# Second attention of two GAT layers: scores from the last head's unit and the other heads' sum, softmax under the last down-projection

## What was changed

Scores of the second attention are linear in its input, and the sum over heads is split: the part of heads 0 to 6 is evicted from the PSUM banks when it is complete (`part_sum`) and its row dots are taken; the part of head 7 is its ELU unit times the product of W2's last slice with `a_src2` and `a_dst2`. That product (`last_wa`, six chunks of 128 rows) is made by two row dots in each of heads 1 to 6, from slices loaded with extra DMAs. TensorE multiplies it with the unit in six steps (`last_source`) and spreads the rest on top (`last_spread`), and the softmax and turn run within the last down-projection. Loads of the second attention's vectors, the bias addition, the gate pair and its product, the low parts and the second weight chunk's halves move accordingly. The zeroing DMAs are interleaved with more weight loads, and the last key batch of each layer goes to the next boundary or feed-forward block. A few buffers are shared differently.

```diff
--- before.py
+++ after.py
...
                 load(n0 + 1, w1[:, 0:D])
                 clear(layer, 0, 1)
                 load(n0 + 2, w1[:, D:2 * D])
-                clear(layer, 1, 3)
+                clear(layer, 1, 2)
                 load(n0 + 3, w2[0:D, :])
+                clear(layer, 2, 3)
+                load(n0 + 4, w1[:, 2 * D:3 * D])
                 clear(layer, 3, 4)
-                with sp.Fori(0, HEADS - 2) as h:
+                load(n0 + 5, w2[D:2 * D, :])
+                with sp.Fori(1, HEADS - 2) as h:
                     load(h * 2 + (n0 + 4), w1[:, bass.ds((h + 2) * D, D)])
...
+                def last_source(k):
+                    if k % 2 == 0:
+                        pe.wait_ge(elu, (HEADS - 1 + HEADS * layer) * 3 + k // 2 + 1)
+                    mm(bank[7][:, 0:N], last_wa[:, 2 * k:2 * k + 1].to_broadcast([P, P]), neg_b[:, k, :], False, False, skip_group_check=True)
+                    for m in range(M):
+                        mm(bank[7][:, N + m:N + m + 1], neg_b[:, k, m * P:(m + 1) * P], last_wa[:, 2 * k + 1:2 * k + 2],
+                           False, k == K - 1, skip_group_check=True)
+                def last_spread():
+                    pe.wait_ge(scored, HEADS + 9 * layer + 1)
+                    for m in range(M):
+                        last = mm(bank[7][:, m * P:(m + 1) * P], scal[:, m:m + 1].to_broadcast([P, P]), ident[:, :],
+                                  False, True, skip_group_check=True)
+                    last.then_inc(src_row, 1)
                 def down_last(h, n):
 
-                    for _ in range(8):
-                        mm(bank[1][:, :], zero[:, 0:P], zero[:, :], False, False, skip_group_check=True)
+                    seed((7,))
+                    for k in range(4):
+                        last_source(k)
                     weights(n)
-                    for j in range(3):
-                        pe.wait_ge(hid_low, (h + HEADS * layer) * 3 + j + 1)
-                        if j == 1:
-                            continue
-                        for m, (b, c0_, c1, o) in SUMMED:
-                            for k in ((0, 1) if j == 0 else (2, 3, 4, 5)):
-                                last = mm3([(bank[b][:, c0_:c1], of_w(1)(k, o, o + c1 - c0_))],
-                                           part(hid_hi, hid_lo, slice(0, P), k, slice(m * P, (m + 1) * P)), False,
-                                           k == K - 1, skip_group_check=True)
-                            if j == 0:
-                                continue
-                            if b == 1:
-                                last.then_inc(w_used, 2)
-                            elif (b, m) != (2, 0):
-                                last.then_inc(sum_mm, 1)
+                    pe.wait_ge(h_kept, (HEADS + 9 * layer) * 4 + 4)
+                    def piece(i, ks):
+                        m, (b, c0_, c1, o) = SUMMED[i]
+                        for k in ks:
+                            last = mm3([(bank[b][:, c0_:c1], of_w(1)(k, o, o + c1 - c0_))],
+                                       part(hid_hi, hid_lo, slice(0, P), k, slice(m * P, (m + 1) * P)), False,
+                                       k == K - 1, skip_group_check=True)
+                        return last
+                    pe.wait_ge(hid_low, (h + HEADS * layer) * 3 + 1)
+                    piece(0, (0, 1))
+                    piece(1, (0, 1))
+                    for k in (4, 5):
+                        last_source(k)
+                    piece(2, (0, 1))
+                    last_spread()
+                    piece(3, (0, 1))
+                    pe.wait_ge(hid_low, (h + HEADS * layer) * 3 + 3)
+                    piece(0, (2, 3, 4, 5))
+                    piece(1, (2, 3, 4, 5)).then_inc(sum_mm, 1)
+                    piece(2, (2, 3, 4, 5)).then_inc(sum_mm, 1)
+                    piece(3, (2, 3))
+                    turn(HEADS + 9 * layer)
+                    piece(3, (4, 5)).then_inc(w_used, 2)
...
-                down_last(HEADS - 1, n0 + 2 * HEADS)
-                idle(4, 4)
-                spread(HEADS + 9 * layer)
                 if layer == 0:
                     pe.wait_ge(ld_gate, 16)
                     for k in range(K):
-                        pe.transpose(bank[4][:, k * 2 * NCLS:(k + 1) * 2 * NCLS], gp[:, k * P:(k + 1) * P], ident[0:2 * NCLS, 0:2 * NCLS])
+                        last = pe.transpose(bank[6][:, k * 2 * NCLS:(k + 1) * 2 * NCLS], gp[:, k * P:(k + 1) * P], ident[0:2 * NCLS, 0:2 * NCLS])
+                    last.then_inc(gp_turned, 1)
+                else:
+                    idle(6, 2)
+                down_last(HEADS - 1, n0 + 2 * HEADS)
+                pe.wait_ge(aT_low, HEADS + 9 * layer + 1)
+                for m in range(M):
+                    if layer == 0 and m == 1:
+                        pe.wait_ge(gp_low, 1)
+                    nodes(m, NODE_BANKS, [part(aT_hi, aT_lo, slice(0, P), sm, slice(m * P, (m + 1) * P)) for sm in range(M)],
+                          of_h, lambda sm: pe.wait_ge(last_low, 4 * layer + 3 + sm)).then_inc(att2_mm, 1)
+                if layer == 0:
                     pe.wait_ge(gp_diag, 1)
-                    mm(bank[4][0:NCLS, K * 2 * NCLS:(K + 1) * 2 * NCLS], ones[0:2 * NCLS, 0:NCLS], gdiag[:, :]).then_inc(gp_turned, 1)
-                idle(3, 18 if layer == 0 else 20)
-                pe.wait_ge(h_high, (HEADS + 9 * layer) * 4 + 4)
-                turn(HEADS + 9 * layer)
-                parts_kept(HEADS + 9 * layer)
-                for m in range(M):
-                    nodes(m, NODE_BANKS, [part(aT_hi, aT_lo, slice(0, P), sm, slice(m * P, (m + 1) * P)) for sm in range(M)],
-                          of_h).then_inc(att2_mm, 1)
+                    mm(bank[4][0:NCLS, 0:2 * NCLS], ones[0:2 * NCLS, 0:NCLS], gdiag[:, :]).then_inc(gp_turned, 1)
...
+            def load_last_w(layer, h):
+                act.dma_start(last_w[:, :], t[f"L{layer}_gnn_W2"][bass.ds((HEADS - 1) * D + (h - 1) * P, P), :]).then_inc(ld_last_w, 16)
...
+                        if last_head:
+                            act.wait_ge(w_used, c0 + 18)
+                            for m in range(M):
+                                for (b, c0_, c1, o) in SUM_BANKS[m]:
+                                    keep(part_sum[:, m, o:o + c1 - c0_], bank[b][:, c0_:c1], h_kept)
...
+                def sum_high(i):
+                    m, (b, c0_, c1, o) = SUMMED[i]
                     act.wait_ge(*((w_used, used(c0 + 17)) if b == 1 else (sum_mm, 2 * layer + max(i, 1))))
-                    for out, mark in ((h_sb, h_kept), (h_hi, h_high)):
-                        keep(out[:, m, o:o + c1 - c0_], bank[b][:, c0_:c1], mark)
+                    keep(h_hi[:, m, o:o + c1 - c0_], bank[b][:, c0_:c1], h_high)
+                u = HEADS + 9 * layer
                 if layer == 0:
                     act.wait_ge(gp_turned, 1)
                     keep(w_hi[:, 0, :, FFN0_COLS:FFN0_COLS + 2 * NCLS],
-                         bank[4][:, 0:K * 2 * NCLS].rearrange("p (k c) -> p k c", k=K), gp_high)
-                attend(HEADS + 9 * layer, after)
-                high_chunk(c0 + 19)
+                         bank[6][:, 0:K * 2 * NCLS].rearrange("p (k c) -> p k c", k=K), gp_high)
+                sum_high(0)
+                sum_high(1)
+                def third_and_after():
+                    after()
+                    sum_high(2)
+                attend(u, third_and_after)
+                sum_high(3)
+                high_chunk(c0 + 19, parts=(0,))
...
+            def last_scores(layer, ahead):
+                u = HEADS + 9 * layer
+                trash = scores_b[:, :, :, :].rearrange("p a m n -> p (a m n)")[:, 0:D]
+                def sum_low(i):
+                    m, (b, c0, c1, o) = SUMMED[i]
+                    dve.wait_ge(h_high, u * 4 + max(i + 1, 2))
+                    low_of(h_lo[:, m, o:o + c1 - c0], bank[b][:, c0:c1], h_hi[:, m, o:o + c1 - c0], last_low)
+                def first_pieces():
+                    sum_low(0)
+                    sum_low(1)
+                dve.wait_ge(h_kept, u * 4 + 4)
+                for j in range(2):
+                    for m in range(M):
+                        last = dot(trash, part_sum[:, m, :], last_a[:, j, :], scal[:, 2 * j + m:2 * j + m + 1])
+                        if (j, m) == (0, 1):
+                            last.then_inc(scored, 1)
+                            dve.wait_ge(scored, u + 1)
+                        else:
+                            step(last)
+                low_chunk(C_GAT[layer] + 18)
+                dve.wait_ge(src_row, u + 1)
+                step(tt(scal[:, 2:4], scal[:, 2:4], bank[7][:, N:N + M], add_))
+                softmax(u, layer, first_pieces)
+                sum_low(2)
+                ahead()
+                turned_low(u)
+                sum_low(3)
+            def last_weights(layer, h, j):
+                if j == 0:
```

(196 more changed lines are left out.)

## What the kernel has to compute

```python
def gat_conv(x, src, dst, W, a_src, a_dst, b, heads, out_ch):
    h = (x @ W).reshape(n, heads, out_ch)
    alpha_src = jnp.einsum('nhc,hc->nh', h, a_src)
    alpha_dst = jnp.einsum('nhc,hc->nh', h, a_dst)
    e = jax.nn.leaky_relu(alpha_src[src] + alpha_dst[dst], NEG_SLOPE)
    ... softmax of e over the edges of each dst -> alpha ...
    msg = h[src] * alpha[:, :, None]
    return segment_sum(msg, dst).reshape(n, heads * out_ch) + b
h = gat_conv(x, src, dst, W1, a_src1, a_dst1, b1, 8, D)     # D = 768, x is layer-normed
h = jax.nn.elu(h)
out = gat_conv(h, src, dst, W2, a_src2, a_dst2, b2, 1, D)   # W2: 6144 x 768
```

## The kernel as it stood

| | us |
|---|---|
| median of 3 runs | 1344.08 (1340.72 to 1344.81) |
| the profiled execution's own time | 1338.48 |
| its span in the trace | 1336.7 |
| TensorE (PE) busy | 1272.1 (95%) |
| VectorE (DVE) busy | 994.8 (74%) |
| ScalarE (ACT) busy | 643.2 (48%) |
| GpSimd (POOL) busy | 198.3 (15%) |
| chain that ended last | PE 79%, DVE 12%, ACT 3%, DMA 3%, issue 2% |

### One profiled run, no edit

The page is one execution under the profiler, slowest core; times in us unless marked ns, Lnnn a source line. Parts: engine busy times, 40 slices in busy tenths (PEclk is TensorE's granted clock), DMA queues, the critical chain, the costliest instruction groups (busy, mean ns, idle before and its releaser), DMA issues.

```text
span 1336.7 us, 20982 instructions
## 1 busy us (share of the span) xinstructions
PE 1272.1 (95%) x7760; PEld 1131.4 (85%) x7778; DVE 994.8 (74%) x1639; ACT 643.2 (48%) x835; POOL 198.3 (15%) x160
## 2 busy tenths in 40 slices
PE   6999999988899999988898999999999999999997
PEld 4788999965888999967677889888888988888886
DVE  6998888987798888986867666655666665566676
ACT  5666566545566566545345433333443333343342
POOL 0023443430024443430000000000000000000200
PEclk9999999999999999999999999999999999999999
DMA  9495666654445666544245444554444454443640
GB/s 336 161 269 174 180 208 201 176 145 125 147 172 173 186 208 195 182 117 143 87 166 184 177 157 168 190 186 162 157 157 159 185 185 177 157 157 142 203 119 31
DMA packets 103929, 227.40 MB, mean 170 GB/s; under 512 B 16759, under 2 KB 34999, under 8 KB 103889
## 3 DMA queue, kind: packets, MB, share of 16 engines
q1 hardware_dynamic: 72972, 192.43, 40.6%
q10 hardware_dynamic: 20980, 31.78, 8.5%
q0 software_dynamic: 9936, 2.66, 2.2%
HBM read 216.56 MB, written 10.29 MB: 170 GB/s over the span
## 4 chain that ended last, share of the span: by engine, by line
PE 79%; DVE 12%; ACT 3%; DMA 3%; issue 2%; DVEq 0%; ACTq 0%; SPq 0%
PE bank L445 78%; DVE w_lo L1369 3%; DMA w_in<-L_gnn_W 2%; ACT w_hi L1011 1%; DVE stats L1407 1%; PE bank L541 1%; DVE h_lo L1369 1%; PE bank L484 1%; DMA w_in<-L_gnn_W_root 1%; DMA x_sb<-x 1%; DVE neg_b L1372 0%; DVE hid_lo L1369 0%; DVE x_sb L1369 0%; DVE xT_lo L1369 0%; DVE scores_b L1375 0%
## 5 line engine op out<-in xcount | busy, mean ns | idle before, releaser
L1011 ACT ACTIVATE w_hi<-w_in 128x2304 fp32r<-128x2304 f32 (+4 forms) x162 | 328.9, 2063 | 233.2 <-PE bank L445 198.7
L1369 DVE TENSOR_TENSOR w_lo<-w_in,w_hi 128x2304 fp32r<-128x2304 f32 (+4 forms) x162 | 396.6, 2477 | 58.3 <-ACT w_hi L1011 58.2
L445 PE MATMUL bank<-w_hi,xT_hi 128*128 128x384 f32 (+3 forms) x942 | 322.9, 343 | 6.2 <-DVE xT_lo L1369 4.2
L445 PE MATMUL bank<-w_lo,xT_hi 128*128 128x384 f32 (+3 forms) x942 | 306.2, 337 | 0.0
L445 PE MATMUL bank<-w_hi,hid_hi 128*128 128x512 f32 (+3 forms) x858 | 293.8, 342 | 7.6 <-DVE hid_lo L1369 4.4
L445 PE MATMUL bank<-w_lo,hid_hi 128*128 128x512 f32 (+3 forms) x858 | 271.3, 337 | 0.0
L445 PE MATMUL bank<-w_hi,xT_lo 128*128 128x384 f32 (+3 forms) x942 | 244.9, 338 | 0.0
L445 PE MATMUL bank<-w_hi,hid_lo 128*128 128x512 f32 (+3 forms) x858 | 224.9, 338 | 0.0
L445 PEld LDWEIGHTS bank<-w_hi,xT_hi 128*128 128x128 f32 (+1 forms) x942 | 176.4, 187 | 32.6 <-issue 5.7
L445 PEld LDWEIGHTS bank<-w_hi,hid_hi 128*128 128x128 f32 (+1 forms) x858 | 161.5, 188 | 44.5 <-issue 5.9
L1945 DVE SCALAR_TENSOR_TENSOR neg_b<-bank,rinv,neg_b 128x512 f32<-128x512 f32 (+1 forms) x136 | 77.4, 611 | 153.3 <-PE bank L445 153.3
(11 more groups left out here) (253 smaller groups left out, 1509.4 us busy)
## 6 DMA issues: line engine op xcount, KB each, us to landing
w_in<-L_gnn_W_rel SPq DMA_DIRECT2D x68, 1152.0 KB, 5.6
w_in<-L_gnn_W SPq DMA_DIRECT2D x66, 1152.0 KB, 5.7
table<-zrow SPq DMA_DIRECT2D x4, 2304.0 KB, 16.4
scores_b<-table ACTq DMA_DIRECT2D x34, 256.0 KB, 2.9
a_bc<-L_gnn_a_src ACTq DMA_DIRECT2D x18, 384.0 KB, 3.8
a_bc<-L_gnn_a_dst ACTq DMA_DIRECT2D x18, 384.0 KB, 5.3
key_row<-key_rows ACTq DMA_DIRECT2D x16, 256.0 KB, 5.5
w_in<-ffn_out SPq DMA_DIRECT2D x4, 864.0 KB, 6.0
```

The lines of the kernel that those rows point to most:

```text
L445: return pe.matmul(out, lhsT, rhs, start=start, stop=stop, **kw)
L1011: act.activation(out, ps, func, **kw).then_inc(mark, 1)
L1369: return dve.tensor_tensor(out, a, b, op)
```

## Forecast, written ahead of the run

One chain through all engines was taken to set the time at the end of each attention layer; of 7.3 us summed per layer 6 were taken, 12 for two layers, giving 1332 us, range 1325 to 1339.

## Timing with the edit

The edit hardly moved the run time (-0.3%).

| | before | after |
|---|---|---|
| median, 20 runs each | 1344.13 us (1338.34 to 1346.89) | 1340.69 us (1332.94 to 1346.42) |
| ratio to before, 95% interval | | 0.997 [0.9956, 0.9984] |
| profiled execution's own time / span | 1338.48 / 1336.7 us | 1340.88 / 1339.1 us |

The change gains about 3.5 us where 12 were forecast. The profiled execution of before is one of its quicker ones, so its span must not be set against that of after as it stands; two more traces of the kernel before are among the experiments.

The account below looks back on a forecast made before the run.

Parts of the forecast that it names:

- the moved zeroing and key batches I price at nothing: Zeroing DMAs and key batches that the change moves: claimed to cost no time.
- a sum of 7.3 us a layer: End of each attention layer: 10.8 + 1.8 - 1.0 - 1.4 - 2.9 = 7.3 us gained; 6 taken.
- gap of 10.8 us: Between last down-projection matmul and second attention, in each layer: scores, softmax, turn and low parts, to run beneath the projection.
- the 1.0 that was left in the sum: Behind the last projection: last piece's eviction and low part, 1.5 us, partly covered by attention matmuls, 1.0 left.
- The matmuls that moved in and the source steps: Among the last projection's matmuls: spread and turn cost 1.4 us, six new source steps at 0.8 each 2.9.
- The clock: Behind the gap TensorE's 24 matmuls take 6.03 us, about 1.8 too many if most run slow; gain 1.8 a layer.
- 1.3 were kept in hand: Per layer 6 us taken of the 7.3 summed, as the boundary behind may return some.
- The row dots: Two of 0.96 us per middle head on VectorE, in waits of 1.01: 0.2 us a head, off TensorE's path.
- the rival that was named: Dots and their loads hold TensorE up 1.5 us in each of twelve heads: about 1350 us; slower had chance 0.06.

## Afterwards

### Why the prediction was wrong, and where it was right

**The main cause.** The change came out at 1340.7 us, 0.997 of the kernel before, because the moved zeroing DMAs took back about 10 us of what the second attention gained. With the zeroing's order alone put back, the changed kernel took 1331.3 us beside 1346.0 for the kernel before, a ratio of 0.9895 [0.9877, 0.9914] against 0.997 [0.9956, 0.9984]. That is a gain of 14 us (0.0105 x 1346) where 12 were forecast, once the forecast's wrong term is removed.

**The step that failed: "the moved zeroing and key batches I price at nothing".** The prediction took the zeroing for background transfer. But a chain hangs on it: four zeroing DMAs, one dummy addition, then 16 batches of four additions that GpSimd issues one after the other. VectorE prepares one batch in almost every head, and may do so only when GpSimd has taken the batch before. The last zeroing DMA was put behind one more weight load that waits for a buffer, and was issued at 79.9 instead of 64.5 us. GpSimd took its first batch 13 us later (106.9 instead of 93.9); the 3.8 us that VectorE's next request had to spare were used up, and VectorE, which also came 1.4 us later, waited 8.0 us. TensorE then stood without a matmul for 8.24 us and resumed at a granted clock of 0.50. After that VectorE waited 0.4 to 1.1 us in each of five heads: a batch took GpSimd 30.9 to 31.5 us there, and a head without a wait 30.5, so the delay was not made up within that layer. A batch does not always take that long. In the kernel before one took 22.6 to 30.5 us, and the spare time grew from 3.8 to 23.8 us over the heads; and with the zeroing late but the row dots left out, the delay was made up by the third head. What sets a batch's length is not settled. The kernel before with only this reordering was slower, 1.0035 [1.0021, 1.0049], though by 4.7 us and not by 10; why the same edit weighs more in the changed kernel is not settled either. In both the wait of VectorE is there, 9.4 and 8.0 us. The other half of the step held where it was looked at: the key batch that was moved to the boundary behind the first layer stands in what had been a wait of VectorE for ScalarE (2.26 us before, 0.30 beside the batch).

**The second attention: right, in part by terms that cancel.** The forecast was a sum of 7.3 us a layer, of which 6 were counted. From the last head's turn (the transpose of its softmax) to the next layer norm's first transpose the traces show 41.8 us before and 34.05 after in both layers, a gain of 7.8 and 7.7. In the second layer the gap of 10.8 us, with only zero matmuls on TensorE, shrank to 0.02, below the 1.0 that was left in the sum. The matmuls that moved in and the source steps cost TensorE 4.1 us (the stretch from the end of the last head's attention to that of the last projection grew from 15.63 to 19.74) where 4.3 were counted; a source step took 0.90 us for an estimate of 0.8. The clock gave back 1.0 us (the second attention's matmuls and the wait behind them took 6.29 us instead of 7.31) where 1.8 were counted; behind the gap it had been 0.60, and it stayed at 1.00. That term differs between executions: in two more traces of the kernel before the clock fell to 0.50 there, and the whole way from turn to transpose took 42.9 us; in the kernel before with the late zeroing it stayed at 1.00, and the way took 40.5.

Not all of the 7.8 stayed, as the forecast had allowed. From that first transpose to that of the next layer norm, behind the first feed-forward block, four traces with the old second attention show 24.0 us and four with the new one 25.4, so 1.4 us came back where 1.3 were kept in hand. With the zeroing put back the traced parts come to 7.8 + 7.7 - 1.4, less 3.0 in the second layer's second head (next paragraph): 11 us, where the times show 14. The other 3 are not traced; that the forecast of 12 lies so near is in part luck.

**The row dots: half right.** The claim was 0.2 us a head, as the two dots that each middle head makes on VectorE stand in waits for ScalarE. For the heads of the loop that holds: with the zeroing put back those waits sum to 1.3 us in the first layer where they had been 12.9, and the heads are still 30.1 to 30.7 us apart. It did not hold for the second head, in which VectorE has no such waits: there the second layer lost 3.0 us, and got them back without the dots. Leaving the dots out as well did not lower the time any further (0.9899 [0.9869, 0.9928] beside 0.9895), so their cost in all is small and not resolved.

**The range** was 1325 to 1339 us, and the 1340.7 measured lie less than 2 above it. It was drawn about the sum with no room for a term priced at nothing, and the rival that was named, dots that hold up TensorE in twelve heads, was not the one that came: with the dots left out and the zeroing late the kernel still took 1338.2 us, 0.9943 [0.9924, 0.9961].

### What to carry to other kernels

Before a background transfer is priced at nothing, follow what waits for it down to the busy engines, and read the spare time at each of those waits: here 3.8 us of spare stood against a shift of 13. Whether a serial chain makes up a late start depends on how long its step is beside the loop it runs with, and the step has to be read anew in the changed kernel: here it was 22.6 to 30.5 us in one kernel and 30.9 to 31.5 in the other, beside heads of 30.5. A change with a large part and small "moved" parts is best timed with the moved parts undone one by one.

### What the runs showed of the hardware

GpSimd's small operations wait out VectorE's large ones. `row_f<-spill,again`, 128x4, took 2.51 us from 91.43 us on in the kernel before, while VectorE wrote `w_lo` until 93.88; in the changed kernel the same operation took 0.19 us (106.72), while VectorE stood waiting. In that trace of the kernel before eight of its sixteen took 2.51 or 2.52 us, and each ended 0.05 to 0.07 us after the `w_lo` beside it. The Trainium skill, "SBUF — State Buffer", section "SBUF: two separate sides", says that the two engines share a pair of ports as an exclusive lock, held for the whole instruction, where VectorE's has two inputs in SBUF, as `w_lo` has; the rows agree with it.

The granted clock behind a short wait of TensorE is not the same from execution to execution. In head 1 of the first layer it was 1.00 after a wait of 1.82 us, 0.57 after 2.82 us in another execution of the same kernel, and 1.00 after 2.86 us in the changed kernel with the zeroing put back. These waits stand before the spread, in which TensorE copies a score over the rows. The first two traces, both of the kernel before, were 4.0 us apart when the next softmax was transposed: 2.5 were there before the spread, behind a weight load that came later, and 1.6 came behind it, with the lower clock. No run here settles what decides the clock.
